# Three pairs of PSUM banks for the last experts, the last odd sums on TensorE, and a one-row convolution split

### What does this kernel compute?

```python
# tok: fake_quant(w) = round(w / s) * s, s = max|w| / 127
e = fake_quant(emb_weight)[tokens]                       # 125 x 128 table
h = relu(causal depthwise conv of 2 taps (fake_quant(conv_weight)) over e)
# attn
u = layernorm(h)
h = h + softmax(tanh(u @ W @ u.T)) @ u
# ffn: 8 experts, top 2
xf = layernorm(h)
probs = softmax(xf @ gate_w + router_gamma)
combine = top-2 of probs, else 0
eo = xf @ expert_w[e] + expert_b[e]                      # for all 8 experts
h = h + sum_e combine[:, e] * (gam[e] * eo + bet[e])
```

### What was edited?

The diff does five things. (1) Tiles 8 to 15 (the last two sequences) take turns at three pairs of banks, with `ps_o` as the third. (2) For the last two tiles TensorE sums the four odd products by matmuls with the identity, and VectorE adds that bank to the accumulator; GpSimd did the sum before. (3) The convolution's weights are quantized and split on one partition and then spread, where they were turned to 128 partitions first; the embedding's quantization has one step fewer between its maximum and the table, by a scaled copy made ahead. (4) The tokens are loaded as 16 rows of 128 where they were 4 of 512, and TensorE spreads them with four matmuls a sequence; the maximum of the embedding is turned directly behind sequence 0's. (5) Routing has 13 steps where it had 14, its semaphores are one for each sequence, and the orders in all the queues are changed; among them the routing of sequences 2 and 3 is interleaved.

```diff
+        THIRD_FROM = 8
-        y = sb("y", [B, S], i32)
-        y_row = sb("y_row", [P, S], fp16)
+        y = sb("y", [B * J, P], i32)
+        y_row = sb("y_row", [P, P], fp16)
-        ROUTE = 14
+        ROUTE = 13
+        for i in range(B * J):
+            if i < J:
+                pair = 0
+            elif i < THIRD_FROM:
+                pair = i % 2
+            else:
+                pair = (i - THIRD_FROM) % 3
+            Y_SLOTS.append(((ps_y, ps_s, ps_o)[pair], used.get(pair, -1 if pair == 0 else -2 - pair)))
+            used[pair] = i
...
-                nc.tensor.matmul(ps_y[b % 2][0:V, :], ident16[:, b:b + 1].to_broadcast([P, V]), y_row[:, :],
-                                 start=True, stop=True).then_inc(rows_mm, 1)
+                for q in range(J):
+                    row = b * J + q
+                    last = nc.tensor.matmul(ps_y[b % 2][0:V, q * P:(q + 1) * P],
+                                            ident16[:, row:row + 1].to_broadcast([P, V]), y_row[:, :],
+                                            start=True, stop=True)
+                last.then_inc(rows_mm, 1)
...
+            def sum_odd(b, j):
+                pe.wait_ge(acc_init, 3 + j % 2)
+                pe.wait_ge(y_odd_done, b * J + j + 1)
+                for n in range(HE):
+                    last = nc.tensor.matmul(ps_ffn[2 + j % 2][:, 0:D], ident[:, :], y_odd[(b * J + j) // 2 % 4][:, j % 2, n, :],
+                                            start=(n == 0), stop=(n == HE - 1))
+                last.then_inc(sum_mm, 1)
...
-            keep_warm(ps_b, 7)
-            turn_conv()
-            keep_warm(ps_b, 3)
-            spread_conv_max()
-            keep_warm(ps_b, 1)
+            keep_warm(ps_b, 9)
+            spread_conv_step()
+            keep_warm(ps_b, 6)
+            spread_taps()
             spread_rows(0)
-            spread_rows(1)
-            keep_warm(ps_b, 1)
             spread_emb_max()
             keep_warm(ps_b, 2)
-            spread_taps()
+            spread_rows(1)
...
+            sum_odd(3, 2)
+            sum_odd(3, 3)
...
+            def conv_steps():
+                dve.wait_ge(loaded["conv"], 16)
+                link(nc.vector.tensor_reduce(conv_top[:, :], conv[:, :], AX.X, ALU.max, apply_absolute_value=True))
+                nc.vector.tensor_scalar(conv_step[:, :], conv_top[:, :], 1.0 / QMAX, None, ALU.mult)\
+                  .then_inc(conv_stepped, 1)
+                dve.wait_ge(conv_stepped, 1)
+                nc.vector.reciprocal(conv_inv[:, :], conv_step[:, :]).then_inc(conv_stepped, 1)
+
+            def split_taps():
+                by_tap = conv[:, :].rearrange("o (d k) -> o k d", k=2)
+                dve.wait_ge(conv_stepped, 2)
+                link(nc.vector.tensor_scalar(taps_coarse[:, :, :], by_tap, conv_inv[:, :], COARSE * ROUND,
+                                             ALU.mult, ALU.add))
...
+            def quant_emb():
+                dve.wait_ge(emb_lifted_done, 1)
+                dve.wait_ge(emb_max_mm, 1)
+                link(nc.vector.tensor_reduce(quant_top[:, :], ps_s[0][:, 0:V], AX.X, ALU.max))
+                link(nc.vector.reciprocal(quant_inv[:, :], quant_top[:, :]))
...
-            def quant_emb():
-                dve.wait_ge(emb_max_mm, 1)
-                link(nc.vector.tensor_reduce(quant_top[:, 0:1], ps_o[1][:, 0:V], AX.X, ALU.max))
-                link(nc.vector.tensor_scalar(quant_step[:, 0:1], quant_top[:, 0:1], 1.0 / QMAX, None, ALU.mult))
-                link(nc.vector.reciprocal(quant_inv[:, 0:1], quant_step[:, 0:1]))
...
+            def finish_from_bank(b, j):
+                dve.wait_ge(acc_step[j % 2], ((b * J + j) // 2 + 1) * HE)
+                dve.wait_ge(sum_mm, SUMMED.index((b, j)) + 1)
+                nc.vector.tensor_tensor(out_sb[b][:, j, :], ps_ffn[2 + j % 2][:, 0:D], acc[b][:, j, :], ALU.add)\
+                  .then_inc(finished[b][j // 2], 1)
...
-            measure_conv()
-            quant_conv()
+            conv_steps()
+            split_taps()
             measure_emb()
-            split_taps()
+            measure_gate()
             quant_emb()
+            make_h_scale()
             quantize_emb()
             make_table()
...
             add_expert(3, 2, 3)
-            add_expert(3, 3, 0)
-            finish(3, 2, 1)
-            add_expert(3, 3, 1)
-            add_expert(3, 3, 2)
             add_expert(3, 3, 3)
-            finish(3, 3, 1)
+            finish_from_bank(3, 2)
+            finish_from_bank(3, 3)
...
             add_odd(3, 0, 2)
-            add_odd(3, 2, 1)
             finish_on_pool(2, 2, 2)
             finish_on_pool(3, 0, 2)
-            finish_on_pool(2, 0, 2)
-            add_odd(3, 3, 1)
```

More of the change, by code:

```diff
@@ L73, in tower_kernel @@
         one = sb("one", [1, 1], fp32)
[L74 to L77, removed]
+        rounder = sb("rounder", [1, 1], fp32)
+        taps_round = sb("taps_round", [1, 2, D], fp32)
+        taps_coarse = sb("taps_coarse", [1, 2, D], fp32)
+        taps = sb("taps", [P, 2, 2, D], fp16)
+        conv_top = sb("conv_top", [1, 1], fp32)
+        conv_step = sb("conv_step", [1, 1], fp32)
+        conv_inv = sb("conv_inv", [1, 1], fp32)
+        emb_lifted = sb("emb_lifted", [P, D], fp32)
         table_hi = sb("table_hi", [P, 2, D], fp16)
@@ L299, in tower_kernel @@
         g_mm = sem("g_mm")
-        route = sem("route")
+        route = [sem(f"route{b}") for b in range(B)]
         gexp_done = sem("gexp_done")
@@ L304, in tower_kernel @@
         prob_step = sem("prob_step")
-        pick_step = sem("pick_step")
+        pick_step = [sem(f"pick_step{b}") for b in range(B)]
         ct_mm = sem("ct_mm")
@@ L389, in spread_conv_max, with spread_conv_step @@
-            def spread_conv_max():
+                for q in range(J):
[4 more added lines that the diff above has]
+                last.then_inc(rows_mm, 1)
+            def spread_conv_step():
+                pe.wait_ge(one_made, 1)
+                pe.wait_ge(conv_stepped, 1)
+                nc.tensor.transpose(ps_s[0][:, P:P + 1], conv_step[:, :].to_broadcast([1, P]), one[:, :])\
+                  .then_inc(conv_step_mm, 1)
@@ new lines, in spread_taps, with spread_emb_max @@
+            def spread_taps():
+                pe.wait_ge(ident16_made, 1)
+                pe.wait_ge(taps_split, 1)
+                for part in range(2):
+                    last = nc.tensor.matmul(ps_s[1][0:V, 2 * part * D:2 * (part + 1) * D],
+                                            ident16[:, 0:1].to_broadcast([P, V]), taps[:, part, :, :],
+                                            start=True, stop=True)
+                last.then_inc(taps_mm, 1)
+            def spread_emb_max():
@@ L398, in spread_emb_max @@
                   .then_inc(emb_max_mm, 1)
[L400 to L407, removed]
@@ L615, in experts @@
                 banks, before = y_slot(b, j)
-                if before is None:
+                if before == -3:
                     pe.wait_ge(tanh_done, B * J)
+                elif before == -4:
+                    pe.wait_ge(h2_done, 2 * B)
                 elif before >= 0:
@@ L694, in _ @@
             bias_rows(0)
+            experts(0, 0, 0)
             experts(0, 0, 1)
-            experts(0, 0, 0)
             turn_h2(1, 0)
@@ L704, in _ @@
             attend(2, 1)
-            experts(0, 2, 0)
             scores(3, 2)
             scores(3, 3)
+            experts(0, 2, 0)
+            experts(0, 1, 1)
             attend(2, 2)
             attend(2, 3)
-            experts(0, 1, 1)
+            attend(3, 0)
+            turn_combine(1)
             experts(0, 3, 0)
-            turn_combine(1)
-            attend(3, 0)
             attend(3, 1)
+            attend(3, 2)
             bias_rows(1)
-            attend(3, 2)
             attend(3, 3)
@@ L730, in _ @@
             experts(1, 2, 1)
-            gate(3)
             experts(1, 3, 1)
+            experts(1, 3, 0)
             experts(2, 0, 1)
-            experts(1, 3, 0)
+            experts(2, 1, 1)
             turn_combine(2)
-            experts(2, 1, 1)
             experts(2, 2, 1)
@@ L757, in _, with round_taps @@
             act.dma_start(conv[:, :], conv_weight.rearrange("d o k -> o (d k)")).then_inc(loaded["conv"], 16)
-            act.dma_start(y[:, :], tokens).then_inc(y_loaded, 16)
+            act.dma_start(y[:, :], tokens.rearrange("b (q t) -> (b q) t", q=J)).then_inc(y_loaded, 16)
             act.wait_ge(warm_made, 1)
             nc.scalar.activation(tables_in[:, :], warm[:, 0:1], ACT.Tanh)
+            def round_taps():
+                act.wait_ge(round_made, 1)
+                act.wait_ge(conv_stepped, 2)
+                nc.scalar.activation(taps_round[:, :, :], conv[:, :].rearrange("o (d k) -> o k d", k=2), ACT.Identity,
+                                     bias=rounder[:, :], scale=conv_inv[:, :]).then_inc(taps_rounded, 1)
             def one_hot_on_scalar(b):
@@ L934, in _ @@
```

(118 more changed lines are left out.)

241 lines of the change are left out of this document (107 added, 134 removed).

### What does the profiler show before the change?

The page is one execution under the profiler, slowest core; times in us unless marked ns, Lnnn a source line. Parts: engine busy times, 40 slices in busy tenths (PEclk is TensorE's granted clock), DMA queues, the critical chain, the costliest instruction groups (busy, mean ns, idle before and its releaser), DMA issues.

```text
span 86.2 us, 1757 instructions; the slowest of 8 cores (84.1 to 86.2 us)
## 1 busy us (share of the span) xinstructions
PE 74.8 (87%) x498; PEld 47.1 (55%) x498; DVE 69.8 (81%) x320; ACT 57.4 (67%) x138; POOL 45.9 (53%) x107
## 2 busy tenths in 40 slices
PE   4959989999999999999999999999998998793300
PEld 3535868964447956696447686983542342330000
DVE  4367699899775479699997999999999996999950
ACT  2419171979989959996968689208899979790000
POOL 5079009444003805049340230785889988998970
PEclk9999999999999999999999999999999999999997
DMA  0202940000000000000000000000000200003033
GB/s 16 49 9 68 293 129 11 0 0 0 0 0 0 0 0 8 8 0 0 0 0 0 4 8 0 0 0 0 0 0 35 86 0 11 0 0 122 0 136 107
DMA packets 3469, 2.37 MB, mean 27 GB/s; under 512 B 482, under 2 KB 3072, under 8 KB 3460
## 3 DMA queue, kind: packets, MB, share of 16 engines
q1 hardware_dynamic: 3450, 2.25, 8.4%
q10 hardware_dynamic: 10, 0.01, 0.2%
HBM read 1.21 MB, written 1.05 MB: 26 GB/s over the span
## 4 chain that ended last, share of the span: by engine, by line
PE 50%; DVE 25%; POOL 10%; issue 4%; DMA 4%; ACT 2%; POOLq 1%; ACTq 1%; DVEq 0%
PE ps_o L561 13%; DVE acc L1276 10%; PE ps_s L544 6%; PE ps_y L628 5%; PE ps_s L522 4%; POOL half_sums L1650 4%; DMA y<-in_x_dram 4%; POOL out_sb L1666 3%; PE ps_o L491 2%; PE ps_a L506 2%; PE ps_o L470 2%; PE ps_y L460 2%; PE ps_a L491 2%; PE ps_a L531 2%; DVE acc L1265 2%
## 5 line engine op out<-in xcount | busy, mean ns | idle before, releaser
L561 PE MATMUL ps_o<-u,probs 128*128 128x129 f32 x128 | 15.5, 277 | 0.0
L561 PEld LDWEIGHTS ps_o<-u,probs 128*128 128x128 f32 x128 | 15.0, 192 | 0.9 <-ACT probs L843 0.6
L1276 DVE SCALAR_TENSOR_TENSOR acc<-ps_y,combine_y,acc 128x128 f32<-128x128 f32 x40 | 13.8, 345 | 1.1 <-PE ps_y L628 0.5
L870 ACT ACTIVATE y_odd<-ps_y,combine_y 128x128 f32<-128x128 f32 x40 | 11.4, 372 | 4.6 <-PE ps_y L628 4.5
L1650 POOL TENSOR_TENSOR half_sums<-y_odd 128x512 f32<-128x512 f32 (+1 forms) x9 | 10.3, 1148 | 4.0 <-ACT y_odd L870 4.0
L628 PE MATMUL ps_y<-expert_hi,h2T_hi 128*128 128x512 f16 x20 | 7.6, 380 | 1.9 <-DVE acc L1276 1.3
L1276 DVE SCALAR_TENSOR_TENSOR acc<-ps_s,combine_y,acc 128x128 f32<-128x128 f32 x24 | 8.3, 347 | 0.3
L843 ACT ACTIVATE probs<-th 128x1024 f32<-128x1024 f32 x8 | 8.4, 1054 | 0.2
L833 ACT ACTIVATE th<-ps_s,unscale 128x512 f32<-128x512 f32 x12 | 7.7, 683 | 0.6 <-PE ps_s L544 0.6
L628 PE MATMUL ps_y<-expert_hi,h2T_lo 128*128 128x512 f16 x20 | 7.6, 379 | 0.0
L628 PE MATMUL ps_y<-expert_lo,h2T_hi 128*128 128x512 f16 x20 | 7.6, 379 | 0.0
(11 more groups left out here) (264 smaller groups left out, 186.6 us busy)
## 6 DMA issues: line engine op xcount, KB each, us to landing
out_dram<-out_sb SPq DMA_DIRECT2D x3, 256.0 KB, 2.0
expert_w<-in_L_ffn_expert_w_dram SPq DMA_DIRECT2D x1, 512.0 KB, 5.7
beta_w<-in_L_ffn_beta_w_dram SPq DMA_DIRECT2D x1, 512.0 KB, 6.8
out_dram<-out_sb SPq DMA_DIRECT2D x2, 128.0 KB, 1.9
attn_w<-n_attention_weights_dram SPq DMA_DIRECT2D x1, 64.0 KB, 3.1
emb<-in_L_tok_emb_weight_dram SPq DMA_DIRECT2D x1, 56.0 KB
conv<-n_L_tok_conv_weight_dram ACTq DMA_DIRECT2D x1, 1.0 KB
emb<-in_L_tok_emb_weight_dram SPq DMA_DIRECT2D x1, 6.5 KB
```

The source lines that it names most:

```text
L561: last = nc.tensor.matmul(o, probs[b % 2][:, t, s * P:(s + 1) * P], u1[b][:, t, 0:D + 1], start=(t == 0), stop=(t == J - 1))
L870: last = nc.scalar.activation(y_odd[i // 2 % 4][:, i % 2, n, :], y, ACT.Copy, scale=combine_y[b][:, j, HE + n:HE + n + 1])
L1276: nc.vector.scalar_tensor_tensor(acc[b][:, j, :], y_slot(b, j)[0][0][:, e * D:(e + 1) * D], combine_y[b][:, j, e:e + 1], acc[b][:, j, :], ...
```

### How fast was the old version?

| | |
|---|---|
| time, median of 3 (range) | 87.89 us (87.81 to 88.21) |
| the profiled execution's own time | 87.95 us |
| its span on the slowest core | 86.2 us |
| spans of the 8 cores | 84.1 to 86.2 us |
| busy: TensorE matmul | 74.8 us (87%) |
| busy: VectorE | 69.8 us (81%) |
| busy: ScalarE | 57.4 us (67%) |
| busy: GpSimd | 45.9 us (53%) |
| chain that ended last | TensorE 50%, VectorE 25%, GpSimd 10%, no wait shown 4%, DMA 4% |

### What happened to the run time?

The edit saved 4.5% of the run time.

The changed kernel takes 83.93 us (median of 9 runs); the kernel before took 87.90 us (median of 10 beside it). The ratio is 0.9545, with a 95% interval of 0.952 to 0.957: 4.0 us less, more than twice the 1.8 us forecast. The profiled execution took 84.05 us, with a span of 82.1 us on its slowest core.

A forecast was written before the change was run, and what follows sets the result against it. The prediction took VectorE to set the last half, behind a serial start and TensorE in the middle. Terms 0.5 + 0.3 + 0.4 + 0.8 = 2.0 us, less 0.2, gave 87.89 - 1.8 = 86.1 us, between 85.0 and 87.5.

The forecast's parts named there:

- the start: From tokens to embedding table: only sequence 0's tokens ahead of the maximum and one VectorE step fewer save 0.5 us.
- the end: Last tiles: with GpSimd's sum of odd experts on TensorE, VectorE's 0.93 us wait goes; counted as 0.8 us.
- the middle: Routing: one step fewer per sequence, 0.12 us each on the path, up to 0.5 us in four; 0.3 counted.
- the danger: Start and routing: one-partition taps delay the table by half a microsecond, interleaved routing makes queues wait; 88.6 us, slower 0.09.
- The gap from 70 to 75 us: VectorE idle 0.76 us, waiting for GpSimd's probabilities and banks; earlier routing and third pair give back about 0.4 us.
- the deduction of 0.2 us for new waits: Whole kernel: 0.2 us taken off the summed 2.0 us for waits that the new orders bring.

### Why the kernel became faster by twice the forecast

The forecast was 86.1 us, four terms of 0.5, 0.3, 0.4 and 0.8 us less 0.2; measured were 83.93 us, from 87.90. The direction was right. Three steps failed: the start was taken for a gain of 0.5 us on every core, the end was priced by VectorE's wait and not by GpSimd's work, and the new orders in the middle were not priced. Below, the slowest and the typical core are medians over a kernel's runs of the longest and of the middle one of its eight spans: 86.1 and 84.4 us before, 81.9 and 81.6 in the changed kernel.

**Main cause.** The largest part of the gain comes from the last two sequences, where both VectorE and GpSimd had work up to the end and the change relieves both. The forecast took VectorE alone for the limit. In the kernel before GpSimd works from 71.94 to 83.70 us with no pause over 0.17 us, and the two sums of odd experts that the change gives to TensorE are 2.6 us of it. With these two sums alone put back on GpSimd the changed kernel took 86.30 us, 2.4 us more, although VectorE's adds were through at 77.32 us (82.87 before). On VectorE's side, with the third pair of banks alone taken away from the changed kernel it took 87.14 us, 3.2 us more, and VectorE was busy for 3.00 us of the stretch from 70 to 75 us instead of 4.96, since it waited for banks. The third pair put alone on the kernel before left its typical core at 84.35 us, the same. With the old start and the old middle and only the last stage new (and the shorter routing), the typical core came down from 84.35 to 82.15 us. So neither the sums nor the banks are the gain by themselves. How much of it is the third pair's is open: with the old order of the last 32 adds the changed kernel took 83.81 us, so the new order is no part of the gain, and the old order with two pairs of banks was not run.

**The start, forecast at 0.5 us on every core.** This step failed in its picture. I read one core, the slowest, and took its chain for that of the kernel. On a core with early tokens the new start brings nothing (the last product of sequence 0's attention starts at 25.09 us before and 25.05 after). On a core with late tokens it brings more than forecast. Before, the largest embedding value stood in TensorE's queue behind the tokens of two sequences, and a core whose tokens came 1.7 us later had its table 1.5 us and that product of its attention 2.1 us later. The tokens still stand ahead of the maximum after the change, but less lies between: from the start of their conversion to the turning of the maximum it was 1.84 us (4.59 to 6.43) and is 0.88 (4.95 to 5.83), and from there to the table 1.76 and 1.48. The first 16 embedding matmuls then took 1.68 us on the late core before; with the new start alone on the kernel before they took 0.90 on cores with late and with early tokens. As the metric is the slowest of eight cores, nearly every run of the kernel before paid for late tokens. With the new start alone it took 86.82 us against 87.67; its slowest core fell from 86.0 to 84.75 us and its median core stayed at 84.5. That is 0.85 us by the time and 1.25 by the spans, about two times the forecast. What I named as the danger, that the taps on one partition would delay the table, is there in small. On a core with early tokens the maximum is found at 4.60 us and turned at 5.30, behind the matmuls of the taps (4.60 to 5.24) and of the tokens. On such cores the table comes at 6.78 to 7.08 us where it came at 6.71 to 6.91, and the typical core with the old start put back was 0.25 us faster.

**The middle.** The 0.3 us for the shorter routing stood for all that lies between the table and the last stage. The new orders there were not priced. Putting them back as well took the typical core from 81.35 to 82.15 us: 0.8 us, all of it from the orders, since the shorter routing was kept in both runs. No run shows what the missing routing step is worth; it is inside the 2.2 us of the last stage.

**The gap from 70 to 75 us, forecast at 0.4 of 0.76 us.** The idle time was read rightly only in part. Most of it is one wait for GpSimd's probabilities, on the slowest core before:
```profile
72.08 0.19 DVE L1246 TENSOR_TENSOR combine_y<-ps_a,prob_y 128x32 f32<-128x32 f32 x1 [0.61 <-POOL prob_lift L1640]
```
No wait for banks shows there. The wait is gone, but the term was also mis-sized by the way it was read: I took busy time for work that cannot shrink. Four adds to one tile in a row take 1.51 us, and the profile counts that as busy throughout, though alternating between two tiles they start 0.26 us apart instead of 0.39. On a core with early tokens, the stretch from the accumulator of sequence 2 to VectorE's last output went from 14.9 to 11.3 us (67.01 to 81.94, 66.13 to 77.41). Of these 3.6 us, 1.5 are waits (0.57 for the probabilities, 0.93 for the sum) and about 1.0 is the order of the adds; three routing steps fewer lie in the stretch, and the rest is not separated.

**The end, forecast at 0.8 us.** The wait of 0.93 us on VectorE is gone as forecast, but this was the smaller side of the step. The price is the work on GpSimd: the two sums put back cost 2.4 us, because VectorE has moved 4.5 us ahead and GpSimd, busy for 4.7 of every 5 us from 65 to 75, has not. The same engine is why not all arrived: VectorE's last output is ready at 77.93 us, GpSimd's at 79.10. With the old order of the 32 last adds VectorE ended 1.0 us later, at 78.92, and the kernel took 83.81 us, no more than with the new order. The shorter adds are thus saved and then waited away, at present.

No run separates the deduction of 0.2 us for new waits.

### What carries over to other kernels?

Where the metric is the slowest of several cores, read the start on a fast and on a slow core before reading anything else: a difference between them that equals the difference of their spans is a price paid at nearly every run, and what lies between a late input and the work queued behind it is worth shortening even where the typical core gains nothing. Where two engines both work up to the end, relieving one of them shows little: here the third pair of banks alone gave nothing, and without the two sums moved off GpSimd 2.4 us of the gain were missing. So look for the second engine before pricing a step by the first one's wait. And a busy engine whose operations each wait for the one before has slack that no idle column shows: compare the start-to-start times of the same operation in different surroundings. It pays only where no other engine ends later.

### What did the runs show of the hardware?

Tokens of 8 KB, issued by the same instruction at 1.3 to 1.4 us on every core, were ready on the cores of one execution between 2.90 and 4.69 us, and in the changed kernel between 3.14 and 4.95; which cores are late differs between the traces. The Trainium skill ("DMA: Bandwidth & Descriptors", section "Latency and other measured facts") gives 0.2 us for an access to HBM on average and 2 us at high load; the spread of 1.8 us here is of that size, but no run here shows that load makes it.

On a core with late tokens TensorE was idle for 1.04 us ahead of the token matmuls, and its first 16 embedding matmuls of 128 columns took 1.68 us in the chain of waits, 0.105 us each, against 0.90 us, 0.056 each, for the next 16. The granted clock is 1.00 in both stretches; 128 columns in 0.105 and in 0.056 us are 1.2 and 2.3 columns per ns, which fits the two levels of the engine's clock, 1.2 and 2.4 GHz. On a core with early tokens, with no such idle time, the first eight took 0.61 us. In the changed kernel, with more filler matmuls ahead and 0.19 us idle before the tokens, they took 0.61 us on a late core too. No run changed the filler alone.

Timeline of the kernel before (three adds to alternating tiles), slowest core.
```profile
74.96 0.34 DVE L1276 SCALAR_TENSOR_TENSOR acc<-ps_y,combine_y,acc 128x128 f32<-128x128 f32 x1
75.22 0.34 DVE L1276 SCALAR_TENSOR_TENSOR acc<-ps_s,combine_y,acc 128x128 f32<-128x128 f32 x1
75.48 0.34 DVE L1276 SCALAR_TENSOR_TENSOR acc<-ps_y,combine_y,acc 128x128 f32<-128x128 f32 x1
```
And four to one tile.
```profile
72.19 1.51 DVE L1276 SCALAR_TENSOR_TENSOR acc<-ps_s,combine_y,acc 128x128 f32<-128x128 f32 x4
```
Starts 0.26 us apart, the second ahead of the first one's end, against (1.51 - 0.35) / 3 = 0.39 us. An add that waits for the add directly before it pays 0.13 us for that. Such adds also read the same bank, which no run separates from the wait; a routing step that reads what the step directly before it wrote starts 0.22 us after it (74.01 and 74.23 us), and an operation that doesn't read it starts 0.11 to 0.13 us after it (74.23 and 74.34, 73.62 and 73.75). The Trainium skill ("VectorE: DVE Perf Modes", section "The DRAIN you can't avoid") states that eight copies took the same time with a semaphore after each as with one after the last, so that it costs nothing extra; for these adds a wait for the result directly before does cost, and the measurement decides.
